# Filler products on TensorE behind the last head pair, and plain products in place of transposes in self attention

## What was changed

Six calls of a new function issue matmuls of 128 x 128 by 512 columns on the first expert's half-precision weights, which are resident, into a PSUM bank that nobody reads; each call stands ahead of a wait of TensorE. In self attention the transposes of the probabilities become plain matmuls against the same identities, so that their results are f32 in PSUM and the copies read f32. ScalarE's copy of the turned merged rows moves ahead of two pieces of expert weights.

```diff
--- before.py
+++ after.py
@@ -933,6 +933,15 @@
             output()
 
 
+def keep_busy(nc, bank, operand, count):
+
+    for _ in range(count):
+        nc.tensor.matmul(bank, operand[:, 0:P], operand[:, 0:512], start=True, stop=True)
+
+
+
+BUSY_NORM, BUSY_TURNED, BUSY_SUMS, BUSY_MERGED, BUSY_NORM2, BUSY_TURNED2 = 16, 2, 6, 3, 14, 2
+
 AH, ADH = 16, 16
 HC = AH // DC
 
@@ -1027,9 +1036,6 @@
         psO = ctx.enter_context(nc.psum_tensor("a_psO", [P, 512], F32))
         acc = psO[:, :].rearrange("p (h v) -> p h v", h=AH)
 
-        def turned_psum(t, buf, dt):
-            return t[:, buf, :].bitcast(dt)[:, 0:2 * NLAT]
-
         consts = sem("consts")
         ln_step = sem("ln_step")
         root_ready = sem("root_ready")
@@ -1126,7 +1132,7 @@
                 act.wait_ge(probs_turned, g + 1)
                 if g >= 2:
                     act.wait_ge(pv, g - 1)
-                nc.scalar.copy(PT_lo[:, g % 2, :], turned_psum(psL, g % 2, F16)).then_inc(rests_copied, 1)
+                nc.scalar.copy(PT_lo[:, g % 2, :], psL[:, g % 2, :]).then_inc(rests_copied, 1)
 
             for g in range(STEPS + TURN_LAG):
                 if g < STEPS:
@@ -1137,10 +1143,10 @@
                     experts.high(nc, act, experts.EARLY, g - STEPS)
 
             nc.scalar.activation(a_spare[:, 0:1], ident[:, 0:1], ACT.Sqrt)
+            act.wait_ge(o_turned, 1)
+            nc.scalar.copy(MT[:, :, :], psH[:, 0, 0:DC * OWN].rearrange("p (c n) -> p c n", c=DC)).then_inc(o_copied, 1)
             experts.high(nc, act, experts.EARLY, TURN_LAG)
             experts.high(nc, act, experts.EARLY + 1, 0)
-            act.wait_ge(o_turned, 1)
-            nc.scalar.copy(MT[:, :, :], psH[:, 0, 0:DC * OWN].rearrange("p (c n) -> p c n", c=DC)).then_inc(o_copied, 1)
 
         @block.vector
         def _(dve):
@@ -1187,7 +1193,7 @@
                 dve.wait_ge(probs_turned, g + 1)
                 if g >= 2:
                     dve.wait_ge(pv, g - 1)
-                nc.vector.tensor_copy(PT_hi[:, g % 2, :], turned_psum(psH, g % 2, BF16)).then_inc(heads_copied, 1)
+                nc.vector.tensor_copy(PT_hi[:, g % 2, :], psH[:, g % 2, :]).then_inc(heads_copied, 1)
 
             for g in range(STEPS + TURN_LAG):
                 if g < STEPS:
@@ -1218,11 +1224,13 @@
         @block.tensor
         def _(pe):
             TERMS = [(0, 0), (0, 1), (1, 0)]
+            keep_busy(nc, psO[:, :], experts.first, BUSY_NORM)
             pe.wait_ge(y_ready, 1)
             for c in range(DC):
                 for r in range(IH):
                     last = nc.tensor.transpose(psH[:, c, r * P:(r + 1) * P], Y[:, r, c * P:(c + 1) * P], ident[:, :])
                 last.then_inc(turned, 1)
+            keep_busy(nc, psO[:, :], experts.first, BUSY_TURNED)
             pe.wait_ge(weights.loaded, weights.LOADS)
             pe.wait_ge(turned_copied, DC)
             for u, (w, oc) in enumerate(QK_UNITS):
@@ -1260,8 +1268,8 @@
                 heads = PM[:, g % BUFS, :].bitcast(BF16)
                 for a in range(0, 2 * NLAT, P):
                     to = slice(a, a + P)
-                    nc.tensor.transpose(turned_psum(psH, g % 2, BF16)[:, to], heads[:, 2 * a + 1:2 * (a + P):2], ident_b[:, :])
-                    last = nc.tensor.transpose(turned_psum(psL, g % 2, F16)[:, to], PL[:, g % BUFS, to], ident_h[:, :])
+                    nc.tensor.matmul(psH[:, g % 2, to], heads[:, 2 * a + 1:2 * (a + P):2], ident_b[:, :], start=True, stop=True)
+                    last = nc.tensor.matmul(psL[:, g % 2, to], PL[:, g % BUFS, to], ident_h[:, :], start=True, stop=True)
                 last.then_inc(probs_turned, 1)
 
             def pv_step(g):
@@ -1290,10 +1298,12 @@
                     turn_step(g - TURN_LAG)
                 if g >= PV_LAG:
                     pv_step(g - PV_LAG)
+            keep_busy(nc, psS[:, 0, :], experts.first, BUSY_SUMS)
             pe.wait_ge(o_ready, 1)
             for c in range(DC):
                 last = nc.tensor.transpose(psH[:, 0, c * OWN:(c + 1) * OWN], merged[:, c * P:(c + 1) * P], ident[:, :])
             last.then_inc(o_turned, 1)
+            keep_busy(nc, psS[:, 0, :], experts.first, BUSY_MERGED)
             pe.wait_ge(o_copied, 1)
             for c in range(DC):
                 last = nc.tensor.matmul(psS[:, 1, 0:D], MT[:, c, :], C[3][:, c, :], start=(c == 0), stop=(c == DC - 1))
@@ -1593,10 +1603,12 @@
         def _(pe):
             TERMS = [(0, 0), (0, 1), (1, 0)]
             Zs, As = (Z_hi, Z_lo), (A_hi, A_lo)
+            keep_busy(nc, psR[:, :], experts.first, BUSY_NORM2)
             pe.wait_ge(z_ready, 1)
             for c in range(DC):
                 last = nc.tensor.transpose(psT[:, c * OWN:(c + 1) * OWN], Z[:, 0, c * P:(c + 1) * P], ident[:, :])
             last.then_inc(turned, 1)
+            keep_busy(nc, psR[:, :], experts.first, BUSY_TURNED2)
             pe.wait_ge(turned_copied, 1)
             pe.wait_ge(experts.small_loaded, 32)
             for c in range(DC):
```

## The program it belongs to

```python
x = x + xattn(ctx_1024, layernorm(x))   # 16 heads of 64, keys from 4096 context rows and 256 latents
x = x + attn(layernorm(x))              # 16 heads of 16, circulant projections of 256 x 256

# attn
Q, K, V = circulant(x, wq_c, wq_b), circulant(x, wk_c, wk_b), circulant(x, wv_c, wv_b)
attn_weights = softmax(einsum('bqhd,bkhd->bhqk', Q, K) * 16 ** -0.5)
out = circulant(einsum('bhqk,bkhd->bqhd', attn_weights, V), wo_c, wo_b)

x = x + ffn(layernorm(x))
# ffn: one shared expert and 16 routed ones, of which each row takes 4
routed = sum(g[:, e:e+1] * ((silu(x @ w1[e].T) * (x @ w3[e].T)) @ w2[e].T) for e in range(16))
```

## Baseline

| | before |
|---|---|
| median of 3 runs | 614.17 us |
| profiled execution, its own time | 612.94 us |
| span of the slowest core (3) | 610.4 us |
| TensorE busy | 548.1 us (90%) |
| VectorE busy | 480.9 us (79%) |
| ScalarE busy | 396.5 us (65%) |
| GpSimd busy | 191.4 us (31%) |
| self attention block | 514.9 to 554.4 us |
| mixture block | 554.7 to 610.4 us |
| granted clock, core 3, whole span | 0.950 |

### One profiled run, no edit

One profiled execution on the slowest core, in us unless ns is written; L12 is line 12 of the kernel. 1 busy time (PEld: TensorE's weight loads), 2 busy tenths in 40 slices (PEclk: granted clock), 3 DMA queues, 4 the chain that ended last, 5 costly groups with the idle time before them and its releaser, 6 DMA issues. The chain is left out here.

```text
span 610.4 us, 16279 instructions; the slowest of 8 cores (609.3 to 610.4 us)
## 1 busy us (share of the span) xinstructions
PE 548.1 (90%) x6538; PEld 427.8 (70%) x6538; DVE 480.9 (79%) x717; ACT 396.5 (65%) x809; POOL 191.4 (31%) x238
## 2 busy tenths in 40 slices
PE   0359999999999999999999999999999996885786
PEld 0345689579857976896688579768976895664784
DVE  6997878878877978798879779877988775564786
ACT  0785676568667856775686668567756663472774
POOL 5103720561075017303710560075027301130222
PEclk9858999999999999999999999999999999765999
DMA  7833621451155025412621451163015201970000
GB/s 194 231 49 91 143 80 28 113 121 55 36 131 135 15 60 137 119 27 69 151 69 28 117 116 56 38 140 87 2 45 132 60 2 49 283 237 1 2 3 9
DMA packets 48490, 52.85 MB, mean 87 GB/s; under 512 B 7584, under 2 KB 35616, under 8 KB 47904
## 3 DMA queue, kind: packets, MB, share of 16 engines
q1 hardware_dynamic: 48416, 51.83, 34.0%
HBM read 23.36 MB, written 0.13 MB: 38 GB/s over the span
## 5 line engine op out<-in xcount | busy, mean ns | idle before, releaser
L663 DVE TENSOR_TENSOR PL<-PR 128x1024 f16<-128x1024 f32 x136 | 166.4, 1228 | 39.5 <-ACT PR L497 38.5
L650 DVE TENSOR_REDUCE maxes<-psS 128x2 f32<-128x1024 f32 x128 | 150.8, 1220 | 31.6 <-PE psS L806 31.6
L497 ACT ACTIVATE PR<-psS 128x1024 f32<-128x1024 f32 x136 | 139.8, 1028 | 45.6 <-PE psS L818 45.5
L380 POOL TENSOR_TENSOR K_lo<-Kf,K_hi 128x512 f16<-128x512 f32 x56 | 64.6, 1154 | 250.2 <-ACT Kf L463 226.6
L387 POOL TENSOR_TENSOR VP<-Vf,VP 128x256 f16<-128x256 f32 x136 | 92.3, 679 | 44.5 <-ACT VP L490 30.8
L829 PE MATMUL psK<-VP,PR 128*128 128x129 f16 x1088 | 84.6, 220 | 0.2 <-ACT PR L497 0.2
L818 PE MATMUL psS<-QA,KS 128*128 128x256 f16 x544 | 81.9, 273 | 0.9
L818 PE MATMUL psS<-QB,KU 65*128 65x256 f16 x544 | 80.6, 272 | 0.0
L829 PEld LDWEIGHTS psK<-VP,PR 128*128 128x128 bf16 x1088 | 71.5, 98 | 6.4 <-ACT PR L497 1.9
L724 PE MATMUL psV<-Wqkv_hi,XT_hi 128*128 128x128 f16 x544 | 75.0, 219 | 0.7
L724 PE MATMUL psV<-Wqkv_lo,XT_hi 128*128 128x128 f16 x544 | 74.8, 219 | 0.0
(11 more groups left out here) (261 smaller groups left out, 854.3 us busy)
## 6 DMA issues: line engine op xcount, KB each, us to landing
W_late<-in_experts SPq DMA_DIRECT2D x11, 768.0 KB, 13.3
KS<-K_hi SPq DMA_DIRECT2D x64, 128.0 KB, 2.3
KS<-K_lo SPq DMA_DIRECT2D x64, 128.0 KB, 2.4
KU<-K_hi SPq DMA_DIRECT2D x64, 128.0 KB, 2.4
W_early<-in_experts SPq DMA_DIRECT2D x6, 768.0 KB, 5.0
W_early<-in_ctx SPq DMA_DIRECT2D x4, 1024.0 KB, 11.5
Wqkv_raw<-in_L_xattn_Wkv SPq DMA_DIRECT2D x16, 128.0 KB, 2.7
Wqkv_raw<-in_L_xattn_Wq SPq DMA_DIRECT2D x8, 128.0 KB, 2.3
```

The lines of the kernel that those rows point to most:

```text
L380: nc.gpsimd.tensor_tensor(K_lo[:, slot, cols], Kf[:, u % 2, 0:unit_width(u)], K_hi[:, slot, cols], ALU.subtract).then_inc(k_lo2, 1)
L497: nc.scalar.activation(PR[:, buf, :], psS[:, buf, :], ACT.Exp, scale=S_SCALE).then_inc(probs, 1)
L650: nc.vector.tensor_reduce(maxes[:, u, 2 * i:2 * i + 2], guesses[:, 2 * i:2 * i + 2, :], AX.X, ALU.max).then_inc(guess_read, 1)
L663: nc.vector.tensor_tensor(PL[:, buf, :], PR[:, buf, :], hi, ALU.subtract).then_inc(rest, 1)
```

## On the chip

New time over old: 0.9883, so faster.

| | before | after |
|---|---|---|
| median | 613.72 us | 606.28 us |
| profiled execution, its own time | 612.94 us | 606.34 us |
| span of the slowest core | 610.4 us (core 3) | 604.6 us (core 5) |
| TensorE busy | 548.1 us | 552.2 us |
| VectorE busy | 480.9 us | 485.0 us |

The ratio of after to before is 0.9883, with a 95% interval of 0.9861 to 0.9906: by the ratio about 7.2 us faster, inside the stated range, and 2.2 us less than the 9.4 us of the sum. One of four executions of each kernel fell in a slower state of the chip (690.2 and 629.1 us) and is not in the ratio.

What follows compares the result with a forecast made beforehand. The prediction took TensorE at half clock from about 515 us on as the bound. Projections -1.9, head steps -2.7, earlier copy -1.6, end of self attention -1.3 and mixture -1.9 made -9.4 us: 604.5 us, 8 in 10 between 600 and 611.

Steps and rivals of the forecast that it cites:

- the sum: Whole stretch from about 515 us on: the forecast gains added together, -9.4 us, giving 604.5 us.
- Projections: Self attention's projections: 5.2 us granted away at half clock; the part on the path halves, about -1.9 us.
- The earlier copy of the turned rows: End of self attention: the copy started at 551.41 though its rows were there at 549.76; the swap gives -1.6 us.
- Head steps and their tail: Self attention's head steps, 2.2 us apart, set by half-clock TensorE; at full clock ScalarE or VectorE sets them, -2.7 us.
- Plain products: Head steps: VectorE's copy from 512 f32 numbers should grow by 0.2 us.
- End of self attention: Transposes (0.69 us) and output product (2.07 us) halve at full clock, -1.3 us.
- its slower case: 32-row score products don't keep the clock up, fillers run at half clock, six add 0.7 us: 619 us; no separate chance.
- Mixture: Start of the mixture: halving router product and first two experts would give -3.1 us; routing on VectorE beside them leaves -1.9.

## Looking back

### Why the prediction was right, and which of its steps failed

The main cause of the gain is the fillers. Without them, and with all the rest of the change, the kernel took 0.9976 of the time before; with them 0.9883. They are 5.7 of the 7.2 us. They gained by keeping TensorE at full clock through the two normalizations (-1.8 us in the projections, and most of the -3.05 us at the start of the mixture), and less by what they did in the merge.

**Projections, forecast -1.9 us: right, -1.8.** Sixteen fillers took 3.61 us at full clock (3.4 in the estimate), ended with the normalization still running, and TensorE was granted 1.00 from 515 to 530 us on the slowest core, where it had been 0.74 from 520 to 530. From Y to the first exponential 10.1 us became 8.3.

**The earlier copy of the turned rows, forecast -1.6 us: right.** Transposes and copy went from 2.69 to 1.04 us, and the kernel without fillers, which has the earlier copy and the plain products, was faster than before by 0.0024 of the time, 1.5 us.

**Head steps and their tail, forecast -2.7 us: failed, +0.1.** The sum had it that TensorE at half clock sets the 2.2 us between two head steps and that the change brings the clock back. Both are wrong. The clock did not stay up: in the changed kernel it fell at 530 to 533 us, and on core 1 TensorE was busy without a gap at a granted 0.50 from 532 to 540 us. With the score products on all 128 rows of the array instead of 32 (a kernel that mixes the heads' scores, with the same instructions otherwise) it was 1.00 until 539 to 541.5 us, 6 to 12 us longer, so it is the 32 rows that let the clock fall at 530 to 533 us. The stronger error is the first. With the clock full by that means, the head steps took 14.1 us as at half clock. What sets a step is VectorE's scaling of the row maxima, an instruction of 2 numbers a row: these rows of core 5 of the changed kernel show it.

```profile
537.49 1.04 POOL L1099 TENSOR_TENSOR a_PL<-PM 128x512 f16<-128x512 f32 x1 [1.16 <-ACT PM L1126]
537.57 0.98 DVE L1190 TENSOR_SCALAR nmx<-mx 128x2 f32<-128x2 f32 x1
538.59 0.48 ACT L1126 ACTIVATE PM<-a_psS,nmx 128x256 f32<-128x256 f32 x1 [0.70 <-DVE nmx L1190]
```

The scaling needs nothing of GpSimd, yet it ends at 538.55, just behind the subtraction that started 0.08 us ahead of it, and the exponential starts right behind. Two exponentials with their accumulators (1.02 us), the subtraction (1.04) and the hand-overs (0.14) make 2.2 us, with no TensorE in it. Two runs on top of the 128 rows bear this out: with the subtraction halved all head steps together took 9.87 us instead of 14.1 and the kernel 600.9 us, and with the scaling moved to ScalarE, where it takes 0.22 us beside the whole subtraction, 10.9 us and 602.7 us, against 606.2 us with the 128 rows alone. VectorE's load as such (3.93 of 4 us in the changed kernel, part of it this wait) is no rival: before, with its copy at 0.42 instead of 0.69 us, the head steps took the same 14.16 us. The Trainium skill says in "SBUF — State Buffer", section "Who interferes with whom", that VectorE in a two-port mode and GpSimd share a port pair, that the first to issue holds it for its whole instruction, and that tensor_scalar can enter such a mode. The trace agrees: 0.97 to 0.98 us behind a started subtraction, 0.17 us ahead of one. The runs show the wait itself; that the ports are its reason is not shown by them.

The trace of before had shown it. On core 3 there the scaling ends with the subtraction at 537.7 us:

```profile
536.61 1.04 POOL L1093 TENSOR_TENSOR a_PL<-PM 128x512 f16<-128x512 f32 x1 [1.16 <-ACT PM L1120]
536.83 0.85 DVE L1184 TENSOR_SCALAR nmx<-mx 128x2 f32<-128x2 f32 x1
```

The prediction took the fullness of TensorE for the cause. TensorE at half clock is not far behind, though. In the kernel with transposes and fillers, on a core where the scaling had come first and took 0.17 us, the maxima waited for the scores and started 2.56 us apart (536.03 and 538.59 us), with TensorE busy without a gap at a granted 0.50. Before the change, too, the last maxima started 2.55 us apart and the scalings shrank from 0.85 to 0.50 and 0.17 us while the exponentials still started 2.2 us apart: the scores had a lead, and it was just used up when the steps ended. So in the head steps the early scaling at half clock brought 1 us (13.1 instead of 14.1 on four cores), the full clock with the late scaling nothing, and both together 3 to 4 us.

**Plain products: taken as harmless at +0.2 us a copy; they brought nothing.** VectorE's copy rose from 0.42 to 0.69 us. With the transposes put back under the same fillers the kernel took 604.9 us, ratio 0.9863 against 0.9883, with intervals that overlap, so it is likely but not certain that the plain products cost about 1 us. Where it would lie is in the stages: on four cores head steps of 13.1 instead of 14.1 us, and a clock that was back in time for the fillers of the merge on seven cores. In that run the scaling of the maxima at 534.21 us of core 2 came 0.04 us ahead of the whole subtraction and took 0.17 us, and that step lasted 1.37 us instead of 2.2; that the shorter copy is what lets VectorE be first there is likely, not shown. The Trainium skill's "TensorE: Matmul & The Clock Gate", section "Part 4: PE-mode transpose", holds that the full clock doesn't engage for transposes. By that rule the plain products should have helped; here the clock fell at the same place with either and came back earlier with transposes on most cores, and the measurement decides. Why it came back at 543.5 us on two cores and at 547.5 to 550 on six with the same code is open; those two are the ones on which it had fallen first, at 529.8 us.

**End of self attention, forecast another -1.3 us by halving the transposes and the output product: the size failed, -0.1.** The output product went from 2.18 to 1.16 us. But on six of eight cores the clock was still low at 546 us, so six fillers took 2.72 us (0.5 us more than the wait they fill), three ended 0.4 us after the copy on the median core, and the transposes stayed at 0.63 us. The prediction had the price of the six in its slower case (0.7 us) and left it out of the likely one. These nine fillers are still worth having: without them the kernel took 608.5 us, 0.9933, since they bring the clock back before the second normalization, whose fourteen fillers otherwise take 5.67 us on the slowest core and hold up Z by 2.3 us.

**Mixture, forecast -1.9 us: low, -3.05.** From Z to the router's exponential 9.90 us became 6.86. The sum let the routing on VectorE hold the gain at 1.9 us, with the router product in it (1.04 to 0.62 us). Two things were left out. The transposes ahead of the router product shortened too (0.69 to 0.45 us). And ScalarE loads its exponential table, 1.28 us, only behind the second expert's activation, which waits for the hidden products. Timeline of core 3 before the change:

```profile
565.62 0.39 ACT L1496 ACTIVATE SG<-f_psH 128x256 f32<-128x256 f32 x1 [2.18 <-PE f_psH L1615]
565.70 0.23 DVE L1576 TENSOR_SCALAR far<-far,top 128x16 f32<-128x16 f32 x1
566.33 1.28 ACT L1519 ACT_TABLE_LOAD   x1
567.62 0.22 ACT L1519 ACTIVATE exped<-far 128x16 f32<-128x16 f32 x1
```

And the same core of the changed kernel:

```profile
558.34 0.38 ACT L1506 ACTIVATE SG<-f_psH 128x256 f32<-128x256 f32 x1 [0.96 <-PE f_psH L1627]
559.04 1.28 ACT L1529 ACT_TABLE_LOAD   x1
560.11 0.23 DVE L1586 TENSOR_SCALAR far<-far,top 128x16 f32<-128x16 f32 x1
560.38 0.22 ACT L1529 ACTIVATE exped<-far 128x16 f32<-128x16 f32 x1
```

Before, the router's last step on VectorE was done at 565.93 and its exponential began at 567.62, behind the load; now the load runs beside the routing and the exponential begins 0.04 us behind the last step. That is 1.65 of the 3.05 us, on six of the eight cores; on the other two (2 and 5) the clock came back sooner already before the change, and the exponential had not waited for the load there.

So the range held by some luck, because an error of 2.8 us in the head steps and one of 1.2 us in the merge were partly made up by one of 1.15 us in the mixture. (The terms of the sum add up to 9.4 us; from the 614.17 us of before that gives 604.8 us and not 604.5.)

### What to carry to other kernels

Fillers pay where TensorE waits about as long as a normalization takes and dense work follows: size them for the wait at full clock, and see from the granted clock that they will run at it, since at half clock they take twice as long and stand in front of the real work. A TensorE that is busy all the time need not be what sets the pace: before a term is booked for its clock, follow one step from exponential to exponential and look for an instruction whose length doesn't fit its size. A VectorE instruction of two numbers that takes 1 us beside a GpSimd instruction is such a one; move it to ScalarE or get it issued first. Then ask what comes next: here TensorE at half clock would have set 2.56 us a step, and only with the clock full did all the steps fall to 1.63 us.

### What the runs showed of the hardware that was not expected

- Products on 32 of 128 rows, with transposes or plain products between them, left TensorE at 1.2 GHz while it was busy for 8 us without a gap (532 to 540 us, core 1); with the same instructions on 128 rows it had 2.4 GHz until 539 to 541.5 us.
- The full clock was lost again in the 128-row kernel: TensorE was busy 1.58 to 1.86 of 4 us between 536 and 540 us, and the clock went to 0.50 by 541.5 us on every core. With steps of 1.4 us it was busy 2.59 to 2.84 of these 4 us, and the clock never fell. With steps of 1.63 us it was busy 2.32 us on most cores; the clock fell on six of the eight and stayed on two that show the same 2.32.
- The same scaling of 128 x 2 numbers took 0.17 us when it began 0.04 us ahead of GpSimd's whole subtraction and 0.97 us when it began 0.09 us behind it: a shift of 0.13 us between the two is worth 0.8 us in a step (1.37 instead of 2.2 us).
